# Norm, projections and attention of an audio tower in one block, q and k copied inside SBUF, LSTM weights scaled during the convolution

## What was changed

The first norm, the projections and the attention become one block, with PSUM banks used by turns. The memsets of constants move into the convolution, which also takes over the scaling of the LSTM's weights, two pieces after each of its last 14 sequences. q and k have their channels ordered dimension first, and their parts are copied from SBUF to SBUF into stacks, one pair of stacks for each sequence. v is projected with the tokens as output rows, its bias through a matmul with ones, and goes straight into its tile. The projections have 2 PSUM banks where they had 6. A round of the attention takes two heads and two chunks of queries, so a transposed score matmul moves up to 256 columns. VectorE, not ScalarE, stores the output of the attention. Filler matmuls ("keep_clock") stand in both norms.

```diff
-PAIRS = [(0, 0), (0, 1), (1, 0), (1, 1), (0, 2), (2, 0)]
+PAIRS = [(0, 0), (0, 1), (0, 2), (1, 0), (1, 1), (2, 0)]
+SET_UP_FROM = B_ALL - 14
...
 # convolution block, VectorE
                 for n in range(B_ALL):
                     seq(n, n % 2)
+                    if n >= SET_UP_FROM:
+                        for i in range(2 * (n - SET_UP_FROM), 2 * (n - SET_UP_FROM) + 2):
+                            set_up_lstm(dve, i // 8, i % 8)
 # convolution block, GpSimd
+                nc.gpsimd.memset(one[:, :], 1.0).then_inc(s_c, 1)
+                nc.gpsimd.memset(ones[:, :], 1.0).then_inc(s_c, 1)
+                for i in range(B):
+                    nc.gpsimd.memset(vt[i][:, :, :, HD:2 * HD], 1.0).then_inc(s_c, 1)
+                for i in range(B):
+                    pool.wait_ge(s_c, 2 + B + i)
+                    nc.gpsimd.memset(kk[i][KROWS:ROWS, :, :], 1.0).then_inc(s_c, 1)
...
-            sp.wait_ge(s_store[n], 48)
-            for a, (qp, kp) in enumerate(PAIRS):
-                at = slice(a * HD, (a + 1) * HD)
-                sp.dma_start(qk[par][at, :, :], q_d[n, :, qp, :].rearrange("(h d) t -> d h t", d=HD)).then_inc(s_ld[par], 16)
-                sp.dma_start(kk[par][at, :, :], k_d[n, :, kp, :].rearrange("(h d) t -> d h t", d=HD)).then_inc(s_ld[par], 16)
-            sp.dma_start(vx[par][:, :, :, :], v_d[n]).then_inc(s_ld[par], 16)
+                def stack_q(n, part):
+                    for a, (qp, kp) in enumerate(PAIRS):
+                        if qp == part:
+                            sp.dma_start(qk[n][a * HD:(a + 1) * HD, :, :], parts[0][n][:, part, :]).then_inc(s_ld[n], 16)
+                def stack_k(n, part):
+                    for a, (qp, kp) in enumerate(PAIRS):
+                        if kp == part:
+                            sp.dma_start(kk[n][a * HD:(a + 1) * HD, :, :], parts[1][n][:, part, :]).then_inc(s_ld[n], 16)
+                for n in range(B):
+                    sp.wait_ge(s_split, 4 * n + 1)
+                    stack_q(n, 0)
+                    sp.wait_ge(s_kc, 2 * n + 1)
+                    stack_k(n, 0)
+                    sp.wait_ge(s_split, 4 * n + 4)
+                    stack_q(n, 1)
+                    stack_q(n, 2)
+                    sp.wait_ge(s_kc, 2 * n + 2)
+                    stack_k(n, 1)
+                    sp.wait_ge(s_kr, 2 * n + 2)
+                    stack_k(n, 2)
...
 # TensorE of the one block
+                def keep_clock(to, n):
+                    nc.tensor.matmul(to[:, 0:n], busy[:, 0:C], busy[:, 0:n], start=True, stop=True)
+                def project(n, j):
+                    k = 3 * n + j
+                    to = pr[k % 2]
+                    pe.wait_ge(s_xh, n + 1)
+                    if k >= 2:
+                        m, was = divmod(k - 2, 3)
+                        if was < 2:
+                            pe.wait_ge(s_ge, 2 * m + was + 1)
+                        else:
+                            pe.wait_ge(s_vg, 2 * m + 2)
+                    if j < 2:
+                        nc.tensor.matmul(to[:, 0:T], aw[:, j, :], XH[:, n, :], start=True, stop=True).then_inc(s_pr, 1)
+                    else:
+                        for c in range(NCH):
+                            m = PART[c]
+                            nc.tensor.matmul(to[0:m, c * C:(c + 1) * C], ones[:, 0:m], bp[:, BV], start=True, stop=False)
+                            last = nc.tensor.matmul(to[0:m, c * C:(c + 1) * C], XH[:, n, c * Q:c * Q + m], aw[:, 2, :], start=False, stop=True)
+                        last.then_inc(s_pr, 1)
+                for _ in range(6):
+                    keep_clock(pr[0], 512)
+                centred(0)
+                keep_clock(pr[0], 512)
...
+                for k in range(2, 3 * B):
+                    project(k // 3, k % 3)
...
-                    for q in range(HALF):
+                    for hl in range(2):
                         for at in range(0, PART[k], 32):
                             m = min(32, PART[k] - at)
-                            last = nc.tensor.matmul(t_bank[k % 2][at:at + m, q * Q:q * Q + PART[c]],
-                                                    kk[par][:, HALF * j + q, k * Q + at:k * Q + at + m],
-                                                    qk[par][:, HALF * j + q, c * Q:c * Q + PART[c]], start=True, stop=True)
+                            last = nc.tensor.matmul(t_bank[k % 2][at:at + m, 2 * Q * hl:2 * Q * hl + w],
+                                                    kk[n][:, 2 * hp + hl, k * Q + at:k * Q + at + m],
+                                                    qk[n][:, 2 * hp + hl, 2 * Q * cp:2 * Q * cp + w], start=True, stop=True)
...
 # second norm, TensorE (four banks for the output projection, fillers between the steps)
+                for n in range(B):
+                    nc.tensor.matmul(cen[n][:, 0:T], aw[:, 3, :], XH[:, n, :], start=True, stop=True).then_inc(s_wo, 1)
+                centred(0)
+                centred(1)
+                keep_clock(512)
+                variance(0)
...
+                for _ in range(8):
+                    keep_clock(512)
```

More of the change, by code:

```diff
@@ L166, in set_up_lstm @@
                     nc.vector.tensor_copy(bp[64:BROWS, :], br[64:BROWS, :]).then_inc(s_bz, 1)
+        attn_scope = stack.enter_context(ExitStack())
+        ROWS = KROWS + PARTS
+        kk = [sb(f"k_stack{i}", [ROWS, HEADS, T], bf16, on=attn_scope) for i in range(B)]
+        vt = [sb(f"vt{i}", [Q, NCH, HEADS, 2 * HD], on=attn_scope) for i in range(B)]
+        one = sb("one", [C, 1], on=attn_scope)
+        ones = sb("ones", [BROWS, Q], bf16, on=attn_scope)
+        idb = sb("idb", [Q, Q], bf16, on=attn_scope)
+        s_c = sem("constants_set")
         with ExitStack() as p:
@@ L278, in _ @@
                 nc.vector.tensor_tensor(bn[:, 3:4], tokv[:, 2:3], bn[:, 3:4], ALU.subtract).then_inc(s_bn, 1)
[L283 to L403, removed]
-                            nc.vector.tensor_tensor(normed(n - 1), cen[n - 1][:, 0:T], rb[(n - 1) % 2][:, :], ALU.mult).then_inc(s_xh, 1)
@@ new lines, in audio_tower @@
+            nm = [sb(f"nm{i}", [Q, 4], on=p) for i in range(2)]
+            nr = sb("nr", [Q, 4], on=p)
+            mp = [sb(f"mp{i}", [Q, PARTS, 4], bf16, on=p) for i in range(2)]
+            os = sb("os", [C, 2, Q], on=p)
+            ri = sb("ri", [Q, HEADS], on=p)
+            of = sb("of", [Q, 2, C], on=p)
+            bank = [ps(f"bank{i}", on=p) for i in range(8)]
+            cen, wide, pr = bank[0:4], bank[4:6], bank[6:8]
+            s_bank, t_bank, o_bank, m_bank, f_bank = bank[0:2], bank[2:4], bank[4:6], bank[6], bank[7]
@@ L563, in audio_tower, with of_half, width @@
             block = p.enter_context(nc.Block())
+            HALVES = 8
+            ROUNDS = B * HALVES
             LAG = 2
-            def before(n, back):
-                return n == 0 and back
-            def final(n):
-                return n == B - 1
+            def of_half(g):
+                n, h = divmod(g, HALVES)
+                return n, h // 4, h % 4
+            def width(cp):
+                return PART[2 * cp] + PART[2 * cp + 1]
             @block.sync
             def _(sp):
-                for n in range(1, B):
-                    if n >= 2:
-                        sp.wait_ge(s_av, (n - 1) * HALVES * NCH)
-                    load_qkv(sp, n, n % 2)
@@ new lines, in variance, with spread @@
+                def variance(n):
+                    pe.wait_ge(s_sq, n + 1)
+                    if n >= 2:
+                        pe.wait_ge(s_rb, n - 1)
+                    for c in range(NCH):
+                        last = nc.tensor.matmul(wide[n % 2][0:CH, T + c:T + c + 1], sq[n % 2][:, c * CH:(c + 1) * CH], mean_m[:, 0:1],
+                                                start=True, stop=True)
+                    last.then_inc(s_var, 1)
+                def spread(n):
+                    pe.wait_ge(s_rs, n + 1)
+                    for c in range(NCH):
+                        last = nc.tensor.transpose(wide[n % 2][:, c * CH:(c + 1) * CH],
+                                                   sd[:, n, 1, c:c + 1].broadcast_to([CH, C]), ident[0:CH, 0:CH])
+                    last.then_inc(s_spr, 1)
@@ new lines, in _, with scores @@
+                spread(2)
+                variance(3)
+                project(0, 1)
+                spread(3)
+                for k in range(2, 3 * B):
+                    project(k // 3, k % 3)
+                def scores(g, k):
+                    n, cp, hp = of_half(g)
+                    head, c = 2 * hp + k // 2, 2 * cp + k % 2
+                    if g % HALVES == 0 and k == 0:
+                        pe.wait_ge(s_ld[n], LOADED)
+                    at_least(pe, s_max, 4 * g + k - 1)
@@ L618, in scores, with max_rows @@
                     last.then_inc(s_s, 1)
-                def max_rows(n, h):
-                    g = n * HALVES + h
+                def max_rows(g):
```

(151 more changed lines are left out.)

479 lines of the change are left out of this document (232 added, 247 removed).

## The computation

```python
# x: (32, 500, 64)
win = concat([x[:, i:i + 496, :] for i in range(5)], -1)
h = relu(win @ W.T + b)                                   # (32, 496, 128)
h = (h - mean(h, (0, 1))) * rsqrt(var(h, (0, 1)) + eps) * gamma + beta
# attention, 8 heads of 16
z = layernorm(h)
q, k, v = (gelu(z @ Wj.T + bj) for j in "qkv")            # exact gelu
o = softmax(q @ k.T / 4) @ v                              # per head, 496 x 496
h = h + gelu(o @ Wo.T + bo)
# LSTM with 4 weight sets, one picked for each sequence at each step
z = layernorm(h)
for t in range(496):
    s = argmax(W_sel @ [h_, c_, z_t] + b_sel)
    g = W_ih[s] @ z_t + W_hh[s] @ h_ + b_ih[s] + b_hh[s]
    h_, c_ = lstm_cell(g, c_)
    out_t = h[:, t] + h_
```

## The kernel as it stood

| what | value |
|---|---|
| median of 3 runs | 1475.5 us (1473.91 to 1499.06) |
| the profiled execution's own time | 1475.68 us |
| its span, slowest core (the others from 1464.6) | 1473.9 us |
| mean granted TensorE clock of that core | 0.966 |
| end of the last ReLU of the convolution | 85.1 us |
| four affines of the first norm, 128x496, VectorE | 2490 ns each |
| other VectorE operations on 128x496 f32 in the projections | 674 and 675 ns |
| first scores of the attention | 143.5 us |
| row copies of the 32 rounds, first to last | 149.3 to 292.6 us |
| idle of TensorE put down to "issue", 143 to 340 us | 24.7 us in 15 waits |
| first tanh of the LSTM | 330.3 us |
| data moved by the hardware queue from 100 to 320 us | 13.34 MB |

### Its profile

The page is one execution under the profiler, slowest core; times in us unless marked ns, Lnnn a source line. Parts: engine busy times, 40 slices in busy tenths (PEclk is TensorE's granted clock), DMA queues, the critical chain, the costliest instruction groups (busy, mean ns, idle before and its releaser), DMA issues.

```text
span 1473.9 us, 102181 instructions; the slowest of 8 cores (1464.6 to 1473.9 us)
## 1 busy us (share of the span) xinstructions
PE 1396.6 (95%) x46626; PEld 1138.9 (77%) x46626; DVE 632.2 (43%) x2788; ACT 706.7 (48%) x3750; POOL 118.5 (8%) x467
## 2 busy tenths in 40 slices
PE   7974777989999999999999999999999999999999
PEld 3341666747888888888888888888888888888888
DVE  1244566723444444444444444444444444444443
ACT  2234556844444444444444444444444444444444
POOL 1032111200000000000000000000000000000000
PEclk9976799979999999999999999999999999999999
DMA  9207544000000000000000000000000000000000
GB/s 218 89 1 169 86 60 59 5 2 4 1 2 0 2 0 2 0 2 0 2 0 2 0 2 0 2 0 2 0 2 0 2 0 2 0 2 0 2 2 1
DMA packets 15593, 26.90 MB, mean 18 GB/s; under 512 B 2540, under 2 KB 10876, under 8 KB 15228
## 3 DMA queue, kind: packets, MB, share of 16 engines
q1 hardware_dynamic: 15484, 25.63, 8.6%
HBM read 19.46 MB, written 6.16 MB: 17 GB/s over the span
## 4 chain that ended last, share of the span: by engine, by line
PE 77%; issue 1%; DVE 0%; ACT 0%; POOL 0%; POOLq 0%; DVEq 0%
PE g_ig L965 15%; PE g_lf L965 12%; PE cr L998 8%; PE g_lf L988 8%; PE g_o L972 7%; PE g_o L993 7%; PE g_lf L983 6%; PE g_lf L978 5%; PE g_ig L930 4%; PE g_lf L930 2%; PE g_o L937 2%; PE g_o L923 0%; PE g_ig L923 0%; PE fill L918 0%; PE g_lf L923 0%
## 5 line engine op out<-in xcount | busy, mean ns | idle before, releaser
L965 PE MATMUL g_ig<-wh,hs 128*16 128x128 f32 (+3 forms) x7920 | 309.7, 273 | 1.1 <-issue 1.0
L1118 DVE TENSOR_SCALAR sel<-kc,behind 128x8 f32<-128x8 f32 x495 | 114.3, 231 | 424.4 <-ACT over L1090 424.4
L1090 ACT ACTIVATE over<-g_lf 128x4 f32<-128x4 f32 x495 | 86.2, 174 | 349.7 <-PE g_lf L965 349.7
L965 PE MATMUL g_lf<-wh,hs 128*16 128x68 f32 (+3 forms) x7920 | 215.4, 226 | 0.3 <-DVE hs L1137 0.3
L972 PE MATMUL g_o<-wh,hs 128*16 128x128 f32 (+3 forms) x3960 | 199.9, 273 | 0.0
L965 PEld LDWEIGHTS g_ig<-wh,hs 128*16 128x16 f32 (+3 forms) x7920 | 197.9, 100 | 2.2 <-issue 2.1
L1101 ACT ACTIVATE tc<-g_lf 128x4 f32<-128x4 f32 x496 | 86.0, 173 | 205.3 <-PE g_lf L983 205.3
L988 PEld LDWEIGHTS g_lf<-sel,vv 128*64 128x64 f32 x1980 | 105.2, 134 | 79.2 <-DVE sel L1118 28.2
L1094 ACT ACTIVATE tig<-g_ig 128x128 f32<-128x128 f32 x496 | 137.8, 278 | 38.3 <-PE fill L1019 6.6
L998 PE MATMUL cr<-c,sel 128*24 128x64 f32 (+3 forms) x3960 | 153.5, 226 | 1.3 <-issue 1.3
L1137 DVE SCALAR_TENSOR_TENSOR hs<-g_o,tc 128x4 f32<-128x4 f32 x496 | 80.6, 163 | 169.4 <-ACT tc L1101 168.4
(11 more groups left out here) (140 smaller groups left out, 2090.5 us busy)
## 6 DMA issues: line engine op xcount, KB each, us to landing
X<-x_dram SPq DMA_DIRECT2D x31, 250.0 KB, 11.5
q_stack<-q_scratch SPq DMA_DIRECT2D x24, 124.0 KB, 7.5
k_stack<-k_scratch SPq DMA_DIRECT2D x24, 124.0 KB, 8.1
v_scratch<-vt SPq DMA_DIRECT2D x4, 512.0 KB, 9.2
vx<-v_scratch SPq DMA_DIRECT2D x4, 512.0 KB, 10.5
q_scratch<-parts SPq DMA_DIRECT2D x4, 372.0 KB, 7.3
k_scratch<-parts SPq DMA_DIRECT2D x4, 372.0 KB, 7.4
wx<-w_ih_dram SPq DMA_DIRECT2D x1, 1040.0 KB
```

The lines of the kernel that those rows point to most:

```text
L965: made.append(nc.tensor.matmul(bank[32 * s:32 * s + m, 0:n], hs[:, at:at + m], wh[:, s, half, cols], start=False, stop=True, skip_group_ch ...
L1118: nc.vector.tensor_scalar(sel[tt][:, ROW * nxt:ROW * (nxt + 1)], const(K_PICK)[:, ROW * tt:ROW * (tt + 1)], behind[:, 0:1], 0.5, ALU.is_gt ...
```

## A guess before measuring

TensorE was taken to head the chain of waits in the first 330 us, with the LSTM scan unchanged. Sum: 1475.5 - 11 - 17 - 3 - 32 - 8 + 2 = 1406.5, stated as 1405 us, range 1386 to 1430.

## Measured

Faster: a run takes 2.6% less time than it did.

The changed kernel takes 0.9744 of the time of the kernel before (95% interval 0.9715 to 0.9772), about 1437 us against 1475 us. Its plain median over all executions, 1453.99 us, is higher because in some of them one die ran at a lower clock; the ratio leaves those out. The profiled execution took 1437.21 us, its slowest core 1435.4 us.

The account below looks back on a forecast made before the run.

Parts of the forecast that it names:

- 3.6 us a round, some issue waits staying: Attention rounds: from 4.6 us each to 3.6 with copies issued early, 32 us saved, some waits named issue remaining.
- The LSTM unchanged: LSTM scan: TensorE is busy throughout, so it keeps its roughly 1,144 us from its first tanh.
- First norm 11 us shorter: First norm: 24 us falls to 13, with memsets moved into the convolution and filler matmuls holding the clock.
- at most 2 was forecast: Convolution: VectorE's scaling of the LSTM's weights, moved there, costs at most 2 us.
- Projections and load 17 us shorter: Projections and the 13.2 us reload wait: sequence 0's copies run under later projections, ScalarE sets about 14 us, 17 saved.
- scores can start when the last projection ends: Between projections and attention: sequence 0's copies are hidden under the later projections, so no wait for the reload follows.
- 3 us more from warm first scores: Start of the attention: the first scores run warm, saving 3 us more.
- Attention 32 us shorter: Attention's 32 rounds: 3.6 us each instead of 4.6, with copies issued early and about 6 MB in place of 13.
- The stream of columns is the limit, and halving the number of matmuls buys little: Attention steps of 0.66 us: four 32-column matmuls overlap, so half as many at twice the width gains little by itself.
- the floor that the forecast named: Attention: a round needs 3.3 us at best.
- Second norm and entry 8 us shorter: Second norm and entry to the LSTM: 28 us, mostly cold, of which 8 us is saved.
- The way to the other side: Before the LSTM: four sequences' copies together starve instruction fetch, clock stays low; 60 us of stalls, 1480 us; slower 0.01.

## Afterwards

### Why the prediction had the direction right and the size wrong

The forecast was 1405 us, 70 us less, with a range of 1386 to 1430; the kernel took about 1437 us, 38 us less. The main cause of the measured gain is the route of q, k and v: copied inside SBUF, with v kept in its tile, instead of stored to DRAM and loaded again. Put alone into the kernel before, it took 19.8 us off (1460.12 against 1479.88 us, 13 to 25 us by the interval), about half of the whole. Most of the missing gain is in the rounds of the attention, where 32 us were forecast and 14.4 came. The step that failed there is "3.6 us a round, some issue waits staying": while the copies of all four sequences ran, TensorE's instructions arrived late. The first six rounds took 37.4 us where 3.6 a round makes 21.6; the other 25 took 91.5 where it makes 90.0. With 36 of the 48 copies left out the first six took 21.2 us. Point by point:

- **The LSTM unchanged: right.** From its first tanh to the end both kernels take 1143.6 us.
- **First norm 11 us shorter: right within 1 us.** Measured 10.0 (26.1 to 16.1 us). The stretch ahead of it grew by 1.1 us, where VectorE's scaling of the LSTM's weights now lies (at most 2 was forecast). The four affines took 9.72 us beside GpSimd's memsets and 1.88 us without. With the fillers alone removed the norm took 20.2 us on the slowest core, so they return 4.1 of the 10.0 us, and the moved memsets and the merged block the other 5.9. The GPSIMD Engine Reference of the Trainium skill, section Specifications, states that GpSimd shares its SBUF interfaces with VectorE and contends with VectorE's instructions in a 2-port mode or with two SBUF inputs. The trace agrees as far as the contention goes: 2490 ns for one affine with memsets, 533 without; in which mode the affines ran no row shows.
- **Projections and load 17 us shorter: 12.0.** The step that failed is "scores can start when the last projection ends". That end came 12.0 us after the first Gelu, but TensorE waited another 5.1 us for sequence 0's twelve copies, which share the DMA engines with those of the sequences behind it at 102 GB/s over the stretch. Even with no later copies issued this wait was 4.4 us, so it is mostly those twelve copies themselves. VectorE, not ScalarE, was the busier of the two in the stretch (16.2 of 17.1 us against 13.9): its operations on 128x496 that took 0.67 us in the kernel before took 1.08 on average.
- **3 us more from warm first scores: 0.** The clock was 0.50 again after that wait. It could hardly have paid anyway: eight row maxima of 0.67 us stand in a row on VectorE, 5.4 of the 5.8 us from the first scores to the first row copy.
- **Attention 32 us shorter: 14.4.** Three terms were wrong. (a) "The stream of columns is the limit, and halving the number of matmuls buys little": inside a dense step that is what the rows show, 0.22 us before and 0.21 after, but over whole rounds it is false. With the 1024 wide matmuls cut into 2048 narrow ones the rounds took 12.0 us more, and 17.2 us more once the wait of (b) was out of the way. Of these 17.2 us, 12.4 fell behind the copies, at full clock with idle queues: 8.6 us of idle time, mostly small waits named "issue", in which TensorE waits for no semaphore, and 3.8 us of busy time. The mistake was to read the worth of the wider matmuls off one dense 0.7 us. It made the forecast too cautious: without the wait of (b) the quiet rounds took 3.3 us, not 3.6. (b) A new wait that the forecast did not look for: every fourth round took 5.0 us instead of 3.0 to 3.5, since VectorE stood before a tile that TensorE released only in the next round, with the row maxima queued behind. Moving that one operation of TensorE a round earlier shortened the rounds by 10.1 us, to 1429.25 us in all. (c) The waits from the copies' traffic, the term that made the miss: "some" were to stay; 12.2 of 24.7 us stayed (the longest took 7.5 us, against 4.4 in the kernel before, where the forecast had read 4.3), and the low clock after them. With 36 of the 48 copies left out the rounds took 16.1 us less. At 121 to 135 GB/s the copies last until about 156 us, under the first rounds. It is luck that the other 25 rounds came out at the forecast pace, for there (a) and (b) nearly cancel.
- **Pieces against the whole.** The gain of 14.4 us looks like what the direct copies bring to the rounds (11.9 in the old kernel) plus what the halved number of matmuls brings (12.0), less the new wait (10.1), 13.8 us. That the sum fits is chance, for it fails in both parts of the rounds: the first six got 3.7 us longer, though the direct copies took 8.5 us off them in the old kernel, and the other 25 got 18.1 us shorter. The traces show where those come from: four rounds of the kernel before that lay under the reloads of the third and the fourth sequence took 31.8 us and now take 13.0, as all copies are over by then. That the stacks have room for every sequence, so that no copy waits for a buffer, was not tested alone. Taking (b) and (c) off the measured 128.9 us leaves 102.7 us, 3.3 us for each of the 31 intervals, the floor that the forecast named.
- **Second norm and entry 8 us shorter: 3.2.** From the Gelu of the output projection to the first tanh it is 4.6 us shorter (24.0 against 28.6). The end of the attention gave 1.4 back, and the 16 fillers at the entry of the LSTM, left as they were, still take 5.3 us.
- **The way to the other side** (instructions that arrive late while all copies run, 60 us in all) has its mechanism in the trace, at a quarter of the price: 16.1 us.

What the waits named "issue" are the DMA records show: TensorE's instructions come in pieces of 16 KB, and every such wait of 0.4 us and more in the attention, 390 over eight kernels and eight cores, ended 1.2 to 2.0 us after a piece had landed. Under the copies the pieces of the changed kernel started 12.2 and 11.1 us apart, behind them 4 to 6.5. Not settled: why a piece starts late, whether it queues behind the copies or is asked for late. No record tells when it was asked for.

### What to carry to other kernels

When two engines exchange a tile, look for the place in program order where one of them stands before a release that the other makes only a step later, and for what is queued behind; here one moved call was worth 10 us. A stage's floor from a dense 0.7 us is not its price: look at whole rounds, and make matmuls wider where PSUM has the room, even where the columns are the same. Copies that run under a stage of many small instructions are not free, even if no instruction waits for their data: they cost 16.1 us here, because TensorE's instructions came late and its clock was low after the waits. Before a wait without a semaphore is put down to something vague, look in the DMA records for the queue that brings the instructions.

### What the runs showed of the hardware

- TensorE's instructions come over a DMA queue in pieces of 16 KB. In the changed kernel's rounds with quiet queues a piece came every 4 to 6.5 us and took 0.9 to 1.4 us. Under copies that kept the 16 DMA engines busy throughout, the pieces took 1.5 to 1.7 us and started up to 12.2 us apart, and TensorE stood for up to 7.5 us. In its LSTM no such piece starts after 331 us.
- TensorE's waits named "issue" appear with quiet queues too. From the seventh row copy on there were 67 instructions a microsecond (3185 matmuls and 3174 weight loads in 94.45 us) with 7.5 us in such waits of 1.0 us and less, and 58 a microsecond (4758 in 82.05 us) with none. The rate alone does not tell them: the kernel before made 71 in its own quiet stretch from 253 to 292.6 us, with 1.2 us in such waits, and its LSTM 74.
- Copies of 124 KB from SBUF to SBUF in pieces of 992 bytes, all eight cores at once, moved 121 to 135 GB/s on a core with its 16 DMA engines busy throughout. The page DMA: Bandwidth & Descriptors of the Trainium skill, section Specifications, names 512 bytes as the least transfer for line rate and 435 GB/s as the ceiling of the fabric; the pieces here are above that size and still ran at under a third of the ceiling. Each copy writes only 16 partitions; no run separates what that costs from what the size of the pieces costs.
- In the kernel with narrow matmuls TensorE stood still for 0.57 and soon after for 1.39 us, and a granted clock of 0.50 followed; single waits of 1.41 us in the changed kernel left it at 1.00.
- In the first norm without fillers the granted clock stayed near 0.50 on five cores (20.2 us) and rose on three (0.82 over the stage on one of them, 13.8 us), with the same instructions.
